# First attention: the second group's maxima moved ahead of the first group's scores, the constant matmuls taken out, the first query copies moved up

## The diff under test

The second group's maxima 1 to 3 are made at the end of step -1 and not between the first group's scores. The eight identity matmuls of step 0 and their wait are gone. Both halves of the first group's queries are turned before its first scores for the maxima; the wait for the last key features moves from ahead of the attention to the first weighted values; TensorE goes into the attention two query tiles' halves (one tile) earlier, and VectorE copies the first half of the queries before it normalises the last tile and not after it. The DMAs of even and odd groups count on a semaphore each.

```diff
--- before.py
+++ after.py
@@ -296,7 +296,7 @@
         s_s1 = sem("scores_for_max")
         s_mx = sem("maxima")
         s_mt = sem("maxima_transposed")
-        s_md = sem("maxima_in_stacks")
+        s_md = [sem(f"maxima_in_stacks{r}") for r in range(2)]
         s_s2 = sem("scores")
         s_e = sem("exps")
         s_eh = sem("exps_hi")
@@ -387,7 +387,7 @@
                 slot = SLOTS[n]
                 n += SL * g
                 if slot == 0:
-                    pe.wait_ge(s_md, 64 * (g + 1))
+                    pe.wait_ge(s_md[g % 2], 64 * (g // 2 + 1))
                 if n >= 2:
                     pe.wait_ge(s_eh, n - 1)
                 for w in range(2):
@@ -435,6 +435,8 @@
                 b = g // NG
                 if g:
                     pe.wait_ge(s_o0, 2 * (g - 1) + half + 1)
+                elif half == 0:
+                    pe.wait_ge(s_kf, GT)
                 for n, (e, v) in enumerate(((eh, 0), (eh, 1), (el, 0))):
                     for j in range(G):
                         h = G * (g % NG) + j
@@ -456,9 +458,8 @@
             for it in groups():
                 ahead, now, behind = 0 <= it + 1 < GT, 0 <= it < GT, 0 <= it - 1 < GT
                 if it == 0:
+                    ahead = False
                     pe.wait_ge(s_qn, 2 * T)
-                    pe.wait_ge(s_mt, 1)
-                    busy(pe, 2, 8)
                 if now:
                     scores(it, 0)
                 if ahead:
@@ -482,9 +483,16 @@
                     times_values(it - 1, 1)
                 if now:
                     scores(it, 4)
-                if it + 2 < GT:
+                if it == -2:
+                    queries_in(0, 1)
+                    pe.wait_ge(s_qn, 2 * T - 2)
+                    scores_for_max(0, 0)
+                elif it + 2 < GT:
                     scores_for_max(it + 2, 0)
                     queries_in(it + 2, 1)
+                if it == -1:
+                    for j in range(1, G):
+                        scores_for_max(1, j)
                 if it in (GT - 2, GT - 1):
                     pe.wait_ge(s_qea, GT)
                     pe.wait_ge(s_qed, GT)
@@ -514,7 +522,7 @@
             sp.wait_ge(s_mt, g + 1)
             for q in range(P // R1):
                 sp.dma_start(qT[P - 1:P, g % 3, :, :].rearrange("p j (t q n) -> p (j t) q n", t=TB, q=P // R1)[:, :, q, :],
-                             mx0T[R1 * q:R1 * q + G, g % 2, :].rearrange("p (t n) -> p t n", n=R1)).then_inc(s_md, 16)
+                             mx0T[R1 * q:R1 * q + G, g % 2, :].rearrange("p (t n) -> p t n", n=R1)).then_inc(s_md[g % 2], 16)
 
         def attention_act(act):
             for it in groups():
@@ -559,7 +567,7 @@
             def maxima_transposed(g):
                 dve.wait_ge(s_mx, 2 * G * (g + 1))
                 if g >= 2:
-                    dve.wait_ge(s_md, 64 * (g - 1))
+                    dve.wait_ge(s_md[g % 2], 64 * (g // 2))
                 dve.transpose(mx0T[:, g % 2, :], mx0[:, g % 2].rearrange("p t r -> p (t r)")).then_inc(s_mt, 1)
 
             def weighted(g):
@@ -584,7 +592,7 @@
                 if 0 <= it - 1 < GT:
                     weighted(it - 1)
                 if it + 2 < GT:
-                    if it < 1:
+                    if -2 < it < 1:
                         queries_out(dve, it + 2, 0)
                     maxima(it + 2, (0,))
                 if it == GT - 1:
@@ -1076,6 +1084,8 @@
                 if n == 0:
                     dve.wait_ge(dma["wq"], 16)
                     minus_means(wq, 1).then_inc(s_wc, 1)
+                if n - 1 == NJ - 1:
+                    queries_out(dve, 0, 0)
                 if 0 <= n - 1 < NJ:
                     normalised(n - 1)
                 if n < NJ and JOBS[n][0] == "kv":
@@ -1592,8 +1602,7 @@
                 if what in "qv" and job_of(what, i) in KTJOB:
                     keys_transposed(KTJOB.index(job_of(what, i)))
             keys_transposed(GT - 1)
-            pe.wait_ge(s_qn, 2 * T - 2)
-            pe.wait_ge(s_kf, GT)
+            pe.wait_ge(s_qn, 2 * T - 4)
             pe.wait_ge(s_ones, 2)
             pe.wait_ge(s_vz0, 3 + G)
             pe.wait_ge(s_cst, 2)
```

## The computation

```python
q = (hidden_states @ Wq).reshape(B, N, NH, HD).transpose(0, 2, 1, 3)
k = (encoder_hidden_states @ Wk).reshape(B, M, NH, HD).transpose(0, 2, 1, 3)
v = (encoder_hidden_states @ Wv).reshape(B, M, NH, HD).transpose(0, 2, 1, 3)
q = layernorm(q, q_gamma, q_beta)
k = layernorm(k, k_gamma, k_beta)
scores = jnp.einsum('bhnd,bhmd->bhnm', q, k) * HD ** (-0.5)
attn = jax.nn.softmax(scores, axis=-1)
out = jnp.einsum('bhnm,bhmd->bhnd', attn, v)
...
x = x + jnp.tanh(g_xattn[0]) * xattn(layernorm(x), ctx_1024, ...)
x = x + jnp.tanh(g_ffn[0]) * mixture_of_experts(layernorm(x), ...)
x = x + jnp.tanh(g_xattn[1]) * exp_feature_attention(ctx_1024, layernorm(x), ...)
x = x + jnp.tanh(g_ffn[1]) * top1_experts(layernorm(x), ...)
```

## Where the time went without the edit

| | |
|---|---|
| median of 3 runs (lowest, highest) | 375.13 us (374.98, 376.89) |
| the profiled execution: its time, its span | 372.78 us, 371.0 us |
| TensorE busy in the span | 306.5 us, 83% |
| VectorE, ScalarE, GpSimd busy | 68%, 49%, 44% |
| mean granted clock of TensorE | 0.933 |
| TensorE's first turn of queries begins | 75.92 us |
| the first group's second scores begin | 88.97 us |
| those of the second group begin | 97.12 us |
| identity matmuls (`L351`) of this stage | 8, from 85.56 us |

### Its profile

The page is one execution under the profiler, slowest core; times in us unless marked ns, Lnnn a source line. Parts: engine busy times, 40 slices in busy tenths (PEclk is TensorE's granted clock), DMA queues, the critical chain, the costliest instruction groups (busy, mean ns, idle before and its releaser), DMA issues.

```text
span 371.0 us, 5945 instructions
## 1 busy us (share of the span) xinstructions
PE 306.5 (83%) x1996; PEld 157.6 (42%) x1996; DVE 252.8 (68%) x676; ACT 182.9 (49%) x368; POOL 162.4 (44%) x182
## 2 busy tenths in 40 slices
PE   1987897868699999999779988999999985067992
PEld 0433343444244444556654433433335253036781
DVE  5897977884577777438947988746676675305773
ACT  2355874744666666340153852255552712008991
POOL 4722864782755675469700100222233400610665
PEclk9999998857999999999788999999999999569998
DMA  8910000400000000000300000012212100253010
GB/s 244 288 52 0 2 1 1 153 30 2 1 2 2 0 3 2 0 2 3 114 0 2 0 1 3 1 57 59 61 58 60 56 2 0 81 160 88 24 34 5
DMA packets 13742, 15.35 MB, mean 41 GB/s; under 512 B 2944, under 2 KB 10123, under 8 KB 13584
## 3 DMA queue, kind: packets, MB, share of 16 engines
q1 hardware_dynamic: 12848, 13.38, 12.4%
q0 software_dynamic: 864, 1.58, 1.3%
HBM read 13.28 MB, written 4.01 MB: 47 GB/s over the span
## 4 chain that ended last, share of the span: by engine, by line
PE 43%; DVE 21%; issue 12%; ACT 11%; POOL 9%; DMA 2%; SPq 1%; POOLq 0%; ACTq 0%; DVEq 0%
POOL el L543 6%; PE ps L627 6%; PE ps L351 3%; PE ps L1541 3%; PE ps L1724 2%; ACT kT L1480 2%; PE ps L1710 2%; DVE e L979 2%; PE ps L639 2%; PE ps L665 2%; PE ps L648 2%; PE ps L451 2%; PE ps L660 2%; PE ps L1555 2%; PE ps L614 2%
## 5 line engine op out<-in xcount | busy, mean ns | idle before, releaser
L543 POOL TENSOR_TENSOR el<-e,eh 128x512 f16<-128x512 f32 x40 | 45.5, 1155 | 36.2 <-ACT eh L533 36.2
L530 ACT ACTIVATE e<-ps 128x512 f32<-128x512 f32 x40 | 24.9, 622 | 31.4 <-PE ps L396 16.2
L756 DVE TENSOR_REDUCE qT<-ps 128x2 f32<-128x308 f32 x64 | 27.1, 469 | 18.4 <-PE ps L627 18.4
L555 DVE TENSOR_REDUCE mx<-ps 128x2 f16<-128x308 f32 x64 | 27.9, 480 | 14.8 <-PE ps L382 14.4
L1364 POOL TENSOR_TENSOR big<-stage,big 128x512 f16<-128x512 f32 x16 | 18.5, 1180 | 40.2 <-ACT big L1502 40.2
L627 PE MATMUL ps<-kT,big 64*128 64x308 f32 x128 | 27.7, 469 | 1.7 <-DVE work L1147 1.1
L1380 POOL DMA_INDIRECT out<-work,ids_i x15 | 16.6, 1107 | 25.6 <-DVE work L1255 18.8
L351 PE MATMUL ps<-ident 128*128 128x512 f16 x45 | 16.2, 495 | 13.8 <-issue 13.5
L1662 PE MATMUL ps<-big,work 128*128 128x512 f16 x96 | 23.5, 399 | 3.2 <-DVE work L1107 2.4
L1541 PE MATMUL ps<-stage,ctxT 128*128 128x512 f32 x48 | 24.6, 661 | 1.4 <-DVE work L1071 1.2
L533 ACT ACTIVATE eh<-ps 128x512 f16<-128x512 f32 x40 | 25.1, 627 | 0.0
(11 more groups left out here) (267 smaller groups left out, 716.8 us busy)
## 6 DMA issues: line engine op xcount, KB each, us to landing
stage<-w_in SPq DMA_DIRECT2D x16, 256.0 KB, 2.9
sorted_tokens<-unused_in SPq DMA_DIRECT2D x1, 1927.5 KB, 13.9
stage<-wdown_in SPq DMA_DIRECT2D x1, 1024.0 KB, 5.0
work<-sorted_tokens SPq DMA_DIRECT2D x3, 258.0 KB, 5.4
work<-sorted_tokens SPq DMA_DIRECT2D x3, 256.0 KB, 3.5
stage<-wk_in SPq DMA_DIRECT2D x1, 512.0 KB, 3.4
pay<-x_in SPq DMA_DIRECT2D x1, 512.0 KB, 7.0
stage<-wv_in SPq DMA_DIRECT2D x1, 512.0 KB, 7.8
```

The lines of the kernel that those rows point to most:

```text
L530: act.activation(e32[:, slot, :], ps[:, s_bank(i), :], ACT.Exp).then_inc(s_e, 1)
L543: pool.tensor_tensor(el[:, g % 2, slot, :], e32[:, slot, :], eh[:, g % 2, slot, :], ALU.subtract).then_inc(s_el, 1)
L555: dve.tensor_reduce(mx0[:, g % 2, 2 * half:2 * half + 2, j], ps[:, half, 0:2 * M].rearrange("p (u m) -> p u m", u=2), AX.X, ALU.max).then_ ...
L756: dve.tensor_reduce(mx1[:, g % 2, t, 2 * u:2 * u + 2], ps[:, max_bank(TB * g + t, u), 0:2 * M].rearrange("p (j m) -> p j m", j=2), AX.X, A ...
```

## Expected

The prediction took the changed stage as bound by a chain of VectorE maxima, their transpose, four DMAs and scores. A gain of 2.6 us less 0.6 us for the clock left 2.0 us: 373.1 us, range 371.6 to 375.5.

## On the chip

Run time went down by 0.74%.

The changed kernel took 374.0 us (median of 20 runs, 369.5 to 377.5), the kernel before 377.24 us in the runs beside it (median of 20, 375.0 to 381.2). The ratio is 0.9926, with a 95% interval of 0.9899 to 0.9953: 0.7% faster, between 0.5% and 1.0%. A later measurement of the same kernel gave 0.9897 (0.9856 to 0.9939).

What follows compares the result with a forecast made beforehand.

Steps and rivals of the forecast that it cites:

- The second group's scores had waited 2.4 us for DMAs, and would no longer: Second group's scores on TensorE: they hang on TensorE's order, not the DMAs, and start near 94.5 us, 2.6 us earlier.
- The maxima are made early: VectorE, idle for 4.18 us before 89.75 us, makes the second group's maxima early; they end near 88.7 us.
- The first scores start 0.7 us earlier: First group's scores on TensorE: they start near 88.3 us instead of 89.
- The earlier turn of queries is worth 0.5 us: Queries turned up to 1.5 us earlier in TensorE's idle stretch; with VectorE and ScalarE busy, first maxima gain 0.5 us.
- The clock would cost 0.6 us: First group's scores without the constants: they run at 1.2 GHz until steady work raises the clock, costing 0.6 us.
- Nothing behind that point changes: Behind the start of the second group's scores, nothing in the kernel changes.
- The other side: a clock that stays low into the second group: Clock 0.50 through the second group's first third: 1.7 us more lost, 375.7 us, up to 377; no separate chance given.
- The sum of 2.0 us: Whole predicted gain: second group's scores 2.6 us earlier, less 0.6 us for the clock.

## Review

### Why the prediction was right

In what follows, the constants are the eight identity matmuls that stood ahead of the first group's scores. The first, second and third group's scores are the second scores (keys on the partitions), which need the transposed maxima.

The main cause: the second group's last maxima no longer pass between the first group's scores, and no constants stand behind them on TensorE. Together this took 1.65 to 2.05 us off the path from the first transpose of maxima to the third group's first scores (22.01 us before, 19.96 to 20.36 us in three profiles without constants and with the new order). Neither does it alone. With only the constants taken out of the kernel before, that path took 22.63 us and the whole 1.0012 of before (0.9955 to 1.0068). With the changed kernel's order and copies but the constants kept, it took 22.91 and 22.92 us, and the whole 0.9991 of before (0.9952 to 1.0029) where the change itself gave 0.9897 (0.9856 to 0.9939) on the same chip. The early copies add 0.7 us ahead of that path.

Point by point:

- **The second group's scores had waited 2.4 us for DMAs, and would no longer.** Right. From the end of the transpose to the scores the way through the DMAs took 4.3 us; in the changed kernel 5.7 us pass (90.76 to 96.48), TensorE isn't idle ahead of them, and so the DMAs don't decide. The prediction put those scores 12.5 us behind the first transpose of maxima (94.5 us plus 0.6 for the clock, less 82.6 us, which is 83.14 less the 0.5 us of the earlier copies); 11.8 to 12.2 us were measured.
- **The maxima are made early.** Right: the second transpose came 6.15 us behind the first, not 9.37, and the forecast's 88.7 us comes to 6.1 us.
- **The first scores start 0.7 us earlier.** The direction is right, the size varied. Against the first transpose they came 0.45 us earlier (5.38 for 5.83 us), and another 0.7 us came from the copies where these took effect: 1.1 us in all in the second profile of the changed kernel, 0.3 us in its first. The forecast didn't say what holds them. They are ready for TensorE 4.34 us behind the transpose (measured with the old order and no constants, where nothing else stood in the way), and now come 1.04 us later, since TensorE first finishes the second group's maxima.
- **The earlier turn of queries is worth 0.5 us.** Right in size: from VectorE's last small operation to the first transpose of maxima 6.36 us for 7.05 us. In the first profile of the change nothing of it arrived (7.18 us), since TensorE ran at 1.2 GHz in the stage ahead, turned the queries late, and VectorE waited 0.85 us for them. With the query copies alone put back to their old place the kernel still took 0.9911 (0.9858 to 0.9963) of before, so the whole time doesn't resolve them.
- **The clock would cost 0.6 us.** Right: from the first group's scores to the second's it took 6.39 to 6.80 us with the clock low in most of it, and 5.95 us with the constants kept, a price of 0.44 to 0.85 us. The clock stood at 0.50 until 94.9 us and rose within the first group. The Trainium skill, "TensorE: Matmul & The Clock Gate", in the section "Part 1: The HAM clock gate (the "warmup" mystery)", says that "the default state is throttled, and activity releases the throttle". The trace agrees here, for the clock was 0.50 while TensorE waited in turn for VectorE and ScalarE, and 0.86 over 94.9 to 96.5 us, after TensorE had been busy for 4.82 of the 5.20 us before. Yet from 66 to 70 us of the same execution TensorE was busy throughout and the clock was 0.50, so a busy TensorE alone doesn't tell the clock.
- **Nothing behind that point changes.** Nearly: from the second to the third group's scores 8.18 us instead of 8.03.
- **The other side: a clock that stays low into the second group.** It didn't happen in the changed kernel. With the constants gone and the old order, the clock was 0.50 again behind the DMA wait of the second group, and that group took 9.15 us for 8.03 us in one profile and, with the early copies as well, 8.94 us in another. The kernel before had the same wait (2.40 us) and kept its clock at 1.00; why isn't shown.

The sum of 2.0 us stands against 2.8 us (0.74%, 0.47% to 1.01%) in the measured ratio. Counted from VectorE's last small operation ahead of the first copy of queries to the third group's first scores, against the one profile of before, the gain is 1.5 us in the first profile, 2.5 us in the second and 2.05 us with the copies put back; 2.5 us are 0.67%, inside both intervals of the changed kernel's ratio, and 1.5 us (0.4%) are below both. What a single whole run adds in other stages is larger than this, so the remainder can't be assigned.

That 374.0 us came out so near the forecast's 373.1 us is luck in part. The forecast counted from 375.13 us for the kernel before, which took 377.24 us in the runs beside the change; a gain of exactly 2.0 us would have shown as 375.2 us.

### What to carry to other kernels

Filler that keeps a clock up is free only as far as its engine would wait anyway: here eight matmuls of 3.4 us cost 1.5 us in front of a DMA wait, and 3.4 us once the order had filled that wait with work. So an order and its filler are to be judged together; tried one by one, both parts of this change would have been thrown away. And the clock gives back only as much as the engine is on the path: behind the filler the first group was bound by ScalarE, and twice the clock was worth at most 0.85 us.

### What the runs showed of the hardware

The granted clock differs between executions of one program in stages that no edit touched. From 68 to 70 us, ahead of the changed stage, it was 0.50 in one profile of the changed kernel and 1.00 in the other, with TensorE busy throughout in both. The time mostly goes with it. Executions of the changed kernel at a mean clock of 0.937 and 0.932 had spans of 367.6 and 369.3 us, those at 0.907 and 0.906 had 374.9 and 375.6 us, though 0.922 gave 368.0 us once and 371.4 us came with 0.920. That is 2% between executions, three times the effect of the change. The path behind the first transpose of maxima repeated to 0.2 us (20.36 and 20.17 us), and to 0.01 us with the constants kept; the short piece ahead of it did not (7.18 and 6.36 us).

Four small DMAs of one queue, issued 0.66 us apart, took 4.3 us from the end of the transpose to the scores that need them, of which 2.23 us are from the last issue to the landing. In the chain of the kernel before (SPq is SyncE's queue):

```profile
92.85 0.62 SPq L516
93.47 0.04 issue
93.51 0.62 SPq L516
94.14 0.04 issue
94.18 0.62 SPq L516
94.80 0.04 issue
94.85 2.23 DMA qT<-mx0T
```

That was the longest of the five such waits in the three profiles with the old order: the others took 4.0 to 4.1 us, with 1.66 to 2.06 us from the last issue to the landing. The Trainium skill, "DMA: Bandwidth & Descriptors", in the section "Anatomy of one DMA — SWDGE (gpsimd) path", puts a DMA's fixed part at about 2.0 us whatever it moves; these DMAs take the other path, from SyncE's queue, and the traces are near it with 1.66 to 2.23 us.
